# Moving the reads of the inverse-transformed rows from the sync engine's queue to GpSimd

## What was changed

The ten reads of a pass leave the sync engine's program. GpSimd, which had nothing to do during the layers, runs a loop over all 32 passes: for each k it waits until the write of step k has landed, raises a new semaphore that nothing waits for, and issues the two reads. The waits, tensors and shapes stay as they were, and so do PE's waits for the reads. The sync engine's program now holds, per pass, only its five writes, with the weights' loads between them once per layer.

```diff
-        READ_LAG = 2
...
-                    for step in range(KYS + READ_LAG):
-                        k = step
-                        if k < KYS:
-                            wait_apart(sp, v_high, p * (2 * KYS) + 2 * k + 2, sp_passed)
-                            sp.wait_ge(v_low, p * (2 * KYS) + 2 * k + 2 + FIRST)
-                            sp.dma_start(v_dram[k, :, :, :, :, :].rearrange("s y r h n -> (r h) (s y) n"),
-                                         v_out[:, k % 2, :, :, :].rearrange("p s y n -> p (s y) n")).then_inc(v_out_written[k % 2], 16)
-                        k = step - READ_LAG
-                        if k >= 0:
-                            wait_written(sp, p, k)
-                            sp.dma_start(v_rows[k:80:KYS, :, :].rearrange("p h n -> p (h n)"),
-                                         v_dram[k, :, :, :, :, :].rearrange("s y r h n -> (s y r) (h n)")).then_inc(v_moved[k % 2], 16)
-                            sp.dma_start(v_rows[80 + k:120:KYS, :, :].rearrange("p h n -> p (h n)"),
-                                         v_dram[k, 0, :, :, :, :].rearrange("y r h n -> (y r) (h n)")).then_inc(v_moved[k % 2], 16)
+                    for k in range(KYS):
+                        wait_apart(sp, v_high, p * (2 * KYS) + 2 * k + 2, sp_passed)
+                        sp.wait_ge(v_low, p * (2 * KYS) + 2 * k + 2 + FIRST)
+                        sp.dma_start(v_dram[k, :, :, :, :, :].rearrange("s y r h n -> (r h) (s y) n"),
+                                     v_out[:, k % 2, :, :, :].rearrange("p s y n -> p (s y) n")).then_inc(v_out_written[k % 2], 16)
...
+            def read_rows(p):
+
+                for k in range(KYS):
+                    wait_written(pool, p, k)
+                    pool.sem_inc(read_passed, 1)
+                    pool.dma_start(v_rows[k:80:KYS, :, :].rearrange("p h n -> p (h n)"),
+                                   v_dram[k, :, :, :, :, :].rearrange("s y r h n -> (s y r) (h n)")).then_inc(v_moved[k % 2], 16)
+                    pool.dma_start(v_rows[80 + k:120:KYS, :, :].rearrange("p h n -> p (h n)"),
+                                   v_dram[k, 0, :, :, :, :].rearrange("y r h n -> (y r) (h n)")).then_inc(v_moved[k % 2], 16)
+
+            with pool.Fori(0, GROUPS) as g:
+                with pool.Fori(0, PASSES) as t:
+                    read_rows(g * PASSES + t)
```

More of the change, by code:

```diff
@@ L187, in build_operator @@
         sp_passed = sem("sp_passed")
+        read_passed = sem("read_passed")
         mix_made = sem("mix_made")
```

## The computation

```python
def _spectral_conv(x, w):
    x_ft = jnp.fft.rfft2(x, norm='ortho')
    out = jnp.einsum('bixy,ioxy->boxy', x_ft[:, :, :M1, :M2], w.astype(x_ft.dtype))   # M1 = M2 = 20
    out_ft = jnp.zeros((B, w.shape[1], H, W // 2 + 1), dtype=x_ft.dtype)
    out_ft = out_ft.at[:, :, :M1, :M2].set(out)
    return jnp.fft.irfft2(out_ft, s=(H, W), norm='ortho')

for sw, cw, cb in layers:
    x1 = _spectral_conv(x, sw)
    x2 = jnp.einsum('bchw,oc->bohw', x, cw) + cb[None, :, None, None]
    x = _gelu(x1 + x2)
```

## Baseline

| what | before |
|---|---|
| time, median of 3 runs | 3523.31 us (3519.65 to 3536.69) |
| the profiled execution | 3517.34 us, its span 3515.5 us |
| PE, PEld, DVE, ACT, POOL busy | 75%, 54%, 63%, 51%, 7% of the span |
| granted TensorE clock, mean | 0.823 |
| DMA | 266.89 MB, mean 76 GB/s |
| write of `v_out`, 160 of 512 KB | 4.0 us from issue to landing, median |

### Profiler output for the unedited kernel

How to read it: one execution, slowest core, us unless ns; L and a number is a source line. 1 busy time by engine, 2 the same in 40 slices (tenths; PEclk the granted TensorE clock), 3 DMA queues, 4 the chain that set the end, 5 groups by cost and what they waited for, 6 DMA issues and landing times. The chain is left out here.

```text
span 3515.5 us, 100282 instructions
## 1 busy us (share of the span) xinstructions
PE 2639.6 (75%) x40720; PEld 1889.6 (54%) x40720; DVE 2200.7 (63%) x3712; ACT 1805.6 (51%) x2877; POOL 254.5 (7%) x262
## 2 busy tenths in 40 slices
PE   4887988988888898888888887887355565565565
PEld 1676764377666447667644766763233343343343
DVE  4565666556666656666675665656567757757765
ACT  2465666455566646556673665666034333333335
POOL 1000000000000000000000000000012212212224
PEclk9998998698899869999896998978676766776677
DMA  6355372226545222745522456540000000000000
GB/s 177 83 113 144 93 165 82 26 77 155 112 130 117 82 26 77 171 96 154 111 65 26 134 114 153 113 151 16 21 1 7 1 8 8 1 8 8 1 4 8
DMA packets 613987, 266.89 MB, mean 76 GB/s; under 512 B 440942, under 2 KB 608102, under 8 KB 608486
## 3 DMA queue, kind: packets, MB, share of 16 engines
q1 hardware_dynamic: 613542, 260.41, 31.2%
HBM read 166.57 MB, written 93.80 MB: 74 GB/s over the span
## 5 line engine op out<-in xcount | busy, mean ns | idle before, releaser
L1258 POOL TENSOR_TENSOR eg_hl<-eg,eg_hl 128x384 f16<-128x384 f32 x256 | 243.4, 951 | 3204.3 <-ACT eg_hl L1284 3202.5
L573 DVE TENSOR_TENSOR act_hl<-act,act_hl 128x1024 f16<-128x1024 f32 x320 | 392.2, 1226 | 86.6 <-ACT act L418 80.0
L669 PE MATMUL psum<-act_hl,conv_hl 128*128 128x512 f16 x1536 | 385.1, 387 | 4.7 <-issue 4.7
L697 PE MATMUL psum<-f_hl,pixT 128*128 128x40 f16 x8192 | 271.8, 186 | 149.5 <-DVE rows L590 76.8
L697 PEld LDWEIGHTS psum<-f_hl,pixT 128*128 128x128 f16 x8192 | 248.5, 100 | 182.0 <-DVE rows L590 91.1
L678 PE MATMUL psum<-ident,act_hl 128*128 128x128 f16 x4096 | 323.3, 234 | 18.0 <-DVE pixT L577 17.3
L590 DVE TENSOR_TENSOR rows<-psum,rows 128x320 f16<-128x320 f32 x512 | 229.6, 485 | 143.7 <-ACT rows L426 142.3
L418 ACT ACTIVATE act<-psum,bias 128x1024 f32<-128x1024 f32 x256 | 274.3, 1111 | 70.4 <-PE psum L734 70.4
L426 ACT ACTIVATE rows<-psum 128x320 f16<-128x320 f32 x512 | 207.3, 450 | 194.1 <-PE psum L697 191.0
L623 DVE TENSOR_TENSOR v_out<-psum,v_out 128x512 f16<-128x512 f32 x320 | 206.2, 686 | 139.1 <-ACT v_out L466 139.0
L678 PEld LDWEIGHTS psum<-ident,act_hl 128*128 128x128 f16 x4096 | 265.4, 106 | 34.0 <-DVE pixT L577 24.1
(11 more groups left out here) (189 smaller groups left out, 4794.0 us busy)
## 6 DMA issues: line engine op xcount, KB each, us to landing
scratch_dram<-v_out SPq DMA_DIRECT2D x160, 512.0 KB, 4.0
v_rows<-scratch_dram SPq DMA_DIRECT2D x160, 512.0 KB
v_rows<-scratch_dram SPq DMA_DIRECT2D x160, 256.0 KB
mixw<-split_weights_dram SPq DMA_DIRECT2D x64, 240.0 KB, 5.9
mixw<-split_weights_dram SPq DMA_DIRECT2D x64, 160.0 KB, 5.7
act_hl<-in_sw_dram SPq DMA_DIRECT2D x4, 1600.0 KB, 9.2
split_weights_dram<-pixT SPq DMA_DIRECT2D x2, 1600.0 KB, 11.3
split_weights_dram<-mixw SPq DMA_DIRECT2D x2, 1600.0 KB, 5.8
```

Source lines behind the costliest of these rows:

```text
L573: nc.vector.tensor_tensor(act_chunk(1, at), act_whole(n), act_chunk(0, at), ALU.subtract).then_inc(act_low, 1)
L669: last = nc.tensor.matmul(out, weights[a], data[b], start=start and n == 0, stop=stop and n == 2)
L697: last = nc.tensor.matmul(rows_bank(t)[:, TJ * j:TJ * (j + 1)], whole, f1_hl[:, s, :], start=s == 0, stop=s == 1)
L1258: nc.gpsimd.tensor_tensor(eg_hl[:, s, 1, :], eg[:, s, :], eg_hl[:, s, 0, :], ALU.subtract).then_inc(e_low, 1)
```

## Forecast, written ahead of the run

It took ACT's wait for write landings in the mix stage as the bound: 32 to 48 us more waiting, less at most 12.4 us, plus some issue cost, about +22 us; forecast 3542 us, range 3480 to 3590.

## On the chip

The kernel now needs 5.0% more time.

| what | before | after |
|---|---|---|
| time, median of 4 runs each | 3530.00 us | 3706.74 us (3696.22 to 3721.94) |
| ratio to before, 95% interval | | 1.0505 (1.0452 to 1.0558): slower |
| span of the profiled execution | 3515.5 us | 3710.2 us |
| granted TensorE clock, mean | 0.823 | 0.801 |

The change costs about 177 us, or 5.5 us in each of the 32 passes. From the page of the kernel after: its heading, the busy time by engine, the DMA queues, three groups of instructions and the DMA issues (their last number is the median time from issue to landing).

A forecast was written before the change was run, and what follows sets the result against it.

The forecast's parts named there:

- What bounds the kernel there: Mix stage ending each pass: ACT's wait for write landings (34.9 us) sets the end; the sync engine's queue hardly limits.
- The sum: Whole kernel: 32 to 48 us more waiting, at most 12.4 us returned, some GpSimd issue cost; about +22 us.
- The direction of the main effect: Mix stage: first read begins inside the second write, second read inside the third, so waiting grows.
- The step that failed: Mix stage: reads begun inside awaited writes add 1 to 1.5 us waiting a pass, 32 to 48 us in all.
- The strongest way to the other side: With queues apart, writes pass reads; most of 34.9 and 12.4 us go, time near 3485 us; chance of faster 0.28.
- The terms on the other side of the sum: PE's wait for the read rows: the change returns at most its 12.4 us.
- The two reasons given for them: End of pass: last reads meet fewer others, and mixing weights are asked for about 8 us earlier; at most 12.4 us.
- GpSimd's own issue cost: Reads issued by GpSimd: some of its issue cost comes on top, no size given.

## Looking back

### Why the prediction had the sign right and the size wrong

**The main cause.** The kernel became slower by 5.05% (3706.74 against 3530.00 us) because the third write of each pass, the last that ACT waits for, landed 10.9 us after its issue instead of 3.8 (medians), and ACT's wait for writes grew from 34.9 to 231.1 us. Two parts make this up. One read (0.75 MB), issued 1.8 us ahead of that write instead of 0.5 us behind it, is served first: with the reads left in the sync engine's queue but begun one step earlier, the write took 6.8 us, ACT waited 113.0 us and the kernel took 3595.71 us, 66 us more than before. The second read was issued 1.4 us behind that write, but in another queue, and did not wait its turn: with only the first read begun early by GpSimd and the rest held back, the write took 7.2 us and ACT waited 117.8 us; letting the second read go made it 10.9 and 231.1. In the sync engine's own queue a second read 1.0 us behind the write was there as well, and the write took only the 6.8 us.

**What bounds the kernel there** was read rightly. The prediction said that ACT's wait for the landing of a write lies on the path that sets the end, and that the sync engine's queue is not the limit, as it waited for DVE before nearly every write. After the change ACT waits 196.2 us more and PE's idle time at the two places behind it grew by 144.0 and 25.9 us; the sync engine still waited at most 0.7 us for each write's data. The sum had no term for PE's clock. PE stood idle longer, its mean granted clock fell from 0.823 to 0.801, and the same matmuls took 21.2 us more (2660.8 against 2639.6).

**The direction of the main effect** was right too: the prediction said that reads begun earlier would run inside the second and third write and make the waits longer. They delay the third; the second still landed after 3.3 us, against 3.2. In the pass looked at, they were issued at 1118.06 and 1121.87, around the write of 1120.0.

**The step that failed is the size of this term:** 1 to 1.5 us a pass, 32 to 48 us in all, was forecast, and 6.1 us a pass, 196.2 us in all, was measured. The prediction took it from one pass of the kernel before, where the third write, with a read close by, took 5.4 us (5.1 in its reading), against a median of 4.0 over all writes. That pass was an unusual one: the third write's own median was 3.8 us, and 15 of the 16 steps of its semaphore had come by 1045.5, 3.3 us after the issue; a single late one, at 1047.6, made the 5.4. The read stood behind the write in the same queue, and 995 of the write's 1024 packets had started before the read's first did. So that row shows what a read behind a write costs, and the change put one read in front of the write and a second beside it in another queue, which no row of before has. A better estimate could have been had from rows: the two reads' 1.5 MB at the 383 GB/s of the busiest row shown are 4.1 us, some three times the forecast term, and the measured 7.1 us of delay are more still. The sum itself does not come out either: 32 to 48 us less 12.4 are 27.6 us in the middle, before any issue cost, and not 22, and 22 us on top of the 3523.31 known then are 3545, not 3542. That matters little beside the missing 160 us.

**The strongest way to the other side** was that the writes pass the reads once the queues are apart (3485 us). The runs show the reverse. With the reads on GpSimd at the old times the fourth and fifth write of a pass landed after 14.5 and 13.1 us instead of 6.3 and 7.8, and the kernel took 3657.12 us. The Trainium skill, "DMA: Bandwidth & Descriptors", section "Queues, rings and completion order", says that each DMA engine takes turns between the queues that have work, one whole packet of a queue at a time, a packet there being typically 9 to 17 descriptors. With 512-byte descriptors a turn of the writes would then be 4.6 to 8.7 KB, an estimate from the page's figure. If a 32 KB entry of a read is a turn too, the reads get the larger share of an engine; the reads' early finish fits that, but no run here shows what a turn holds or which engine served which packet.

**The terms on the other side of the sum** were small, as forecast: PE's wait for the rows fell from 12.4 to 9.1 us, against at most 12.4 allowed. The two reasons given for them did not hold, though. The last reads were to meet less traffic, but the fourth and fifth write landed after 9.2 and 10.6 us instead of 6.3 and 7.8. The earlier weight loads gave nothing back: with the loads put back to their old place PE's wait for the rows was 2.5 us, 6.6 less, and the kernel took 3696.59 us.

**GpSimd's own issue cost** was carried as an unpriced extra. None showed: each issue took 0.51 us of an engine that had nothing else to do, and with the last read of each pass alone on GpSimd, where it meets no write, the kernel took 3531.82 us, 1.0023 of before (0.9996 to 1.0050). The Trainium skill, "SBUF — State Buffer", section "SBUF: two separate sides", warns that GpSimd cannot write its descriptors while certain DVE operations hold the port they share. No run here shows a cost of it: the first packet of a pass's first read started 2.28 us after the issue from GpSimd and 2.34 us after the issue from the sync engine (medians).

**What was not settled.** Over the last four microseconds around the late landing only 140 and 73 GB/s moved, and the steps of the write's semaphore say where the time went: in the median pass the first eight of 16 come 5.0 to 6.3 us after the issue, the other eight 9.1 to 10.9. With the second read held back they come after 4.9 to 6.2 and 6.7 to 7.2 us, so that read held up one half of the write alone. A read is two DMAs, of 16 and of 8 rows, 24 packets of 32 KB. That the 8 rows load half of the 16 engines twice would explain the halves, but no run changed the shape of the reads. How the delay splits between packet size and the second queue was not measured either: no run changed the size of the reads' packets.

### What to carry to other kernels

When reads are moved to another engine's queue, first ask which writes they will now meet and who awaits those writes. A single queue keeps an order that may be worth more than an early start: here the awaited write landed after 3.8 us with the reads two steps behind in its own queue, and after 10.9 us with the reads begun early in another, where the first write of a pass, which meets no read, takes 3.2. Ask it of every write that the reads can meet: holding them back until the write that ACT awaits had landed only moved the harm to the last write (19.3 us), whose own read PE needs, and made the kernel the slowest of all (3779.58 us). Gaps in PE's work can also cost more than their length, through the granted clock: in that kernel the same matmuls took 82.8 us longer than before.

### What the runs showed of the hardware that was not expected

- A write of 512 KB in 512-byte packets, alone, lands 3.2 us after its issue (median of the first write of a pass). Beside reads in 32 KB packets from the software queue it took up to 20.8 us, though all reads of the burst together are 3 MB, some 8 us at 383 GB/s.
- A transfer issued later in another queue finished its starts ahead of one issued earlier: of the 24 packets of the read issued at 1121.9 none started later than 1129, while the write issued at 1120.0 landed at 1131.5.
- ACT's wait depends on when the reads begin, and the total time on much more: at the same 32 to 37 us of wait for writes the kernel took 3530 us (before), 3657 us (GpSimd's reads at the old times) or 3780 us (all of them held until the third write had landed).
- A write can be half delayed: of the 16 steps of the third write's semaphore the second read moved the last eight by 2.4 to 3.7 us, and the first eight by 0.1 us or less.
